# Second casts on GpSimd, one product for dt and C, a rebuilt head, and the mixing at the start of a tile

### What is the reference?

```python
xn = layernorm(layernorm(x)) * ln_w + ln_b
proj = xn @ w_xproj
dtr, B, C = proj[..., :64], proj[..., 64:128], proj[..., 128:]
delta = softplus(dtr @ w_dt + b_dt)
A = -exp(A_log)
def step(h, inp):                      # over the 512 tokens of a sequence
    dt, bt, xt, ct = inp
    h = exp(dt[..., None] * A) * h + (dt * xt)[..., None] * bt[:, None, :]
    return h, einsum('bdn,bn->bd', h, ct)
x = x + (y + layernorm(x) * Dp) @ w_out
s = layernorm(x) @ Win + bin_          # 64 values a token
h = relu(s[..., None] * W1 + b1)       # 16 hidden values for each of them
x = x + (einsum('btmh,mh->btm', h, W2) + b2) @ Wout + bout
```

### Which lines change?

- The middle parts of delta and dx, and u - 1 of the softplus, are made on GpSimd instead of ScalarE. On GpSimd the two subtractions and the cast between them now follow one another.
- The rows of dt and of C come from one product of 128 columns. C's copy is 64 rows, and both placings in c_cols read these rows.
- x_hat, made by ScalarE, is gone: GpSimd makes a diagonal of the reciprocal root, and TensorE multiplies x with it as it turns it. x_ln is made with scalar_tensor_tensor in place of tensor_scalar.
- The mixing of a tile (and the addition of x behind it) moves from slots 14 and 15 to slot 0 of the next step, and the feed-forward pieces move two slots later. The turn of x moves from slot 7 to 8, the projection from 12 to 13, and most others follow.
- Head: the sync engine has a list of its own for the first three steps, GpSimd zeroes in pieces of 1,024 values and in another order, A's parts have room of their own (in `hidden`), and of the eight copies of the first inputs VectorE takes four.

```diff
-    STATS_X, NORM_X, MAKE_HAT, TURN_X, SCALE_X = 0, 2, 5, 7, 8
-    PROJECT_DT_B, B_REST, B_MIDDLE, B_LAST, PROJECT_C, SUM_DT, TAKE_T = 12, 11, 13, 12, 14, 15, 15
+    STATS_X, NORM_X, TURN_X, SCALE_X = 0, 2, 8, 9
+    PROJECT, B_REST, B_MIDDLE, B_LAST, SUM_DT, TAKE_T = 13, 12, 15, 15, 15, 15
     EXP_T, SUM_U, LN_U, RECIP_U, TURN_DX_FIRST, TURN_DX = 0, 1, 2, 3, 4, 9
-    DX_REST, DX_MIDDLE, DELTA_FIRST, DELTA_MIDDLE = 8, 12, 8, 11
-    FIRST_INPUTS = (3, 3, 4, 5, 7, 9, 11, 12)
+    DX_REST, DELTA_FIRST = 9, 8
+    FIRST_INPUTS = (4, 4, 5, 6, 8, 9, 11, 12)
...
+    MIX_LATER = 2
     TURN_X1, COPY_X1, SUM_S, HIDDEN = 4, 4, 5, (5, 6, 7, 8)
     SUM_G, BIAS_G, SUM_F, ADD_X1 = (9, 10), 10, 12, 11
...
+        def mix_tile(st, slot):
+            if slot == 0 and 2 <= st.r <= TILES:
+                return -2
+            return -1 if st.r == TILES and slot == LAST_MIX else None
+        def ffn_slot(st, slot):
+            return slot - MIX_LATER if st.r < TILES else slot
...
         def softplus_rest_of_u(eng, st):
             eng.wait_ge(*st.of(u_made, OLD))
+            eng.tensor_scalar(sp_c[:, :, :], sp_u[:, :, :], -1.0, None, ALU.add).then_inc(softplus_steps.handle, 1)
+            eng.wait_ge(*st.of(softplus_steps, OLD, 1))
             eng.tensor_tensor(sp_c[:, :, :], sp_c[:, :, :], sp_e[:, :, :], ALU.subtract)\
                .then_inc(softplus_steps.handle, 1)
...
+        def rest_of_delta(eng, st):
+            eng.wait_ge(*st.of(delta_cast, OLD))
             eng.wait_ge(*st.of(softplus_steps, OLD))
             eng.tensor_tensor(sp_t[:, :, :], sp_t[:, :, :], delta_parts[:, 0, :, :], ALU.subtract)\
                .then_inc(delta_rest.handle, 1)
...
             eng.wait_ge(*st.of(delta_rest, OLD, 1))
+            eng.tensor_copy(delta_parts[:, 1, :, :], sp_t[:, :, :]).then_inc(delta_rest.handle, 1)
+            eng.wait_ge(*st.of(delta_rest, OLD, 2))
             eng.tensor_tensor(delta_parts[:, 2, :, :], sp_t[:, :, :], delta_parts[:, 1, :, :], ALU.subtract)\
                .then_inc(delta_rest.handle, 1)
...
+        def rest_of_dx(eng, st):
             eng.wait_ge(*st.of(dx_rest, OLD))
+            eng.tensor_copy(dx_parts[:, :, 1, :], dx_tok[:, :, :]).then_inc(dx_last.handle, 1)
+            eng.wait_ge(*st.of(dx_last, OLD, 1))
             eng.tensor_tensor(dx_parts[:, :, 2, :], dx_tok[:, :, :], dx_parts[:, :, 1, :], ALU.subtract)\
...
-                    pe.wait_ge(*st.of(hat_made, LEAD))
+                    pe.wait_ge(*st.of(root_placed, LEAD))
                     pe.wait_ge(*st.of(z_made, 0, -1))
                     pe.wait_ge(*st.of(t_taken, LEAD - 1))
                     for h in range(H2):
                         pe.transpose(tr_ps[:, h * P:(h + 1) * P], x_ln[:, h * P:(h + 1) * P], ident[:, :])
                     for h in range(H2):
-                        last = pe.transpose(tr_ps[:, (2 + h) * P:(3 + h) * P], x_hat[:, h * P:(h + 1) * P],
-                                            ident[:, :])
+                        last = mm(tr_ps[:, (2 + h) * P:(3 + h) * P], x_ln[:, h * P:(h + 1) * P], root_diag[:, :],
+                                  start=True, stop=True)
                     last.then_inc(x_turned.handle, 1)
...
-                if slot == PROJECT_DT_B and is_tile(r + LEAD):
-                    pe.wait_ge(*st.of(x_scaled, LEAD))
+                if slot == PROJECT and is_tile(r + LEAD):
+                    pe.wait_ge(*st.of(x_scaled, LEAD, H2))
                     pe.wait_ge(*st.of(dx_rest, LEAD - 1))
+                    xn = xn_t[:, (r + LEAD) % 2, :, :]
                     for h in range(H2):
-                        last = mm(proj_ps[0:RANK, 0:P], wx_sb[:, h, 0:RANK], xn_t[:, (r + LEAD) % 2, h, :],
-                                  start=(h == 0), stop=(h == H2 - 1))
+                        mm(proj_ps[:, 0:P], wx_sb[:, h, 0:RANK + NS], xn[:, h, :], start=(h == 0), stop=(h == H2 - 1))
                     for h in range(H2):
-                        last = mm(b_in_psum(), xn_t[:, (r + LEAD) % 2, h, :], wx_sb[:, h, RANK:RANK + NS],
-                                  start=(h == 0), stop=(h == H2 - 1))
-                    last.then_inc(projected.handle, 1)
-                if slot == PROJECT_C and is_tile(r + LEAD):
-                    pe.wait_ge(*st.of(b_rest, LEAD))
-                    pe.wait_ge(*st.of(proj_copied, LEAD, 1))
-                    for h in range(H2):
-                        last = mm(proj_ps[:, 2 * P:3 * P], wc_sb[:, h, :], xn_t[:, (r + LEAD) % 2, h, :],
+                        last = mm(b_in_psum(), xn[:, h, :], wx_sb[:, h, RANK + NS:RANK + 2 * NS],
                                   start=(h == 0), stop=(h == H2 - 1))
                     last.then_inc(projected.handle, 1)
...
             def finish(st, slot):
                 r = st.r
...
+                tile = mix_tile(st, slot)
+                if tile is not None:
+                    pe.wait_ge(*st.of(z_made, tile))
+                    if slot == 0:
+                        pe.wait_ge(*st.of(out_made, tile - 1))
+                    else:
+                        pe.wait_ge(*st.of(decay_made, tile))
+                    for h in range(H2):
+                        last = mm(post_of(st, tile)[:, 0:D], z_t[:, h, :], wout_sb[:, h, :],
                                   start=(h == 0), stop=(h == H2 - 1))
-                        if h == H2 - 1:
-                            last.then_inc(mixed.handle, 1)
+                    last.then_inc(mixed.handle, 1)
                 if not is_tile(r - 2):
                     return
-                post = post_of(st, -2)
+                post, slot = post_of(st, -2), ffn_slot(st, slot)
...
                         for unit in first_units(st, slot):
-                            place_input(st, 1, unit, first_input_ps(unit))
+                            if unit % 2 == 0:
+                                place_input(st, 1, unit, first_input_ps(unit))
...
-                            act.wait_ge(*st.of(u_made, LEAD - 1, 1))
-                            act.activation(sp_c[:, :, :], sp_u[:, :, :], ACT.Identity, bias=minus_one[:, :])\
-                               .then_inc(u_made.handle, 1)
...
                     if slot == (dx_slot(st) + 1 if first_of_all(st) else DELTA_FIRST):
-                        act.wait_ge(*st.of(softplus_steps, OLD, 4))
+                        act.wait_ge(*st.of(softplus_steps, OLD, 5))
                         act.wait_ge(*st.of(delta_written, OLD - 1))
                         act.activation(delta_parts[:, 0, :, :], sp_t[:, :, :], ACT.Copy).then_inc(delta_cast.handle, 1)
-                    if slot == (dx_slot(st) + 2 if first_of_all(st) else DELTA_MIDDLE):
-                        act.wait_ge(*st.of(delta_rest, OLD, 1))
-                        act.activation(delta_parts[:, 1, :, :], sp_t[:, :, :], ACT.Copy).then_inc(delta_cast.handle, 1)
                     if slot == dx_slot(st):
                         act.wait_ge(*st.of(dx_turned, OLD))
                         act.wait_ge(*st.of(dx_written, OLD - 1))
                         act.activation(by_row_groups(dx_parts[:, :, 0, :]), dx_in_psum(), ACT.Copy)\
                            .then_inc(dx_cast.handle, 1)
-                    if slot == (dx_slot(st) + 1 if first_of_all(st) else DX_MIDDLE):
-                        act.wait_ge(*st.of(dx_rest, OLD))
-                        act.activation(dx_parts[:, :, 1, :], dx_tok[:, :, :], ACT.Copy).then_inc(dx_cast.handle, 1)
                 if not is_tile(st.r + LEAD):
                     return
-                if slot == MAKE_HAT:
-                    act.wait_ge(*st.of(normed, LEAD))
-                    act.wait_ge(*st.of(x_turned, LEAD - 1))
-                    act.activation(x_hat[:, :], x_ln[:, :], ACT.Copy, scale=rstd[:, 1, 1:2])\
-                       .then_inc(hat_made.handle, 1)
...
                 if slot == SCALE_X:
...
                     for h in range(H2):
-                        act.activation(xd_t[:, (st.r + LEAD) % RING, h, :], tr_ps[:, h * P:(h + 1) * P],
-                                       ACT.Copy, scale=by_half[:, 2, h:h + 1]).then_inc(x_scaled.handle, 1)
-                    for h in range(H2):
                         act.activation(xn_t[:, (st.r + LEAD) % 2, h, :], tr_ps[:, (2 + h) * P:(3 + h) * P],
                                        ACT.Identity, bias=by_half[:, 1, h:h + 1], scale=by_half[:, 0, h:h + 1])\
                            .then_inc(x_scaled.handle, 1)
-                if slot == PROJECT_DT_B:
-                    act.wait_ge(*st.of(projected, LEAD, 1))
+                    for h in range(H2):
+                        act.activation(xd_t[:, (st.r + LEAD) % RING, h, :], tr_ps[:, h * P:(h + 1) * P],
+                                       ACT.Copy, scale=by_half[:, 2, h:h + 1]).then_inc(x_scaled.handle, 1)
+                if slot == PROJECT:
+                    act.wait_ge(*st.of(projected, LEAD))
```

(127 more changed lines are left out.)

101 lines of the change are left out of this document (40 added, 61 removed).

### What did one profiled run look like?

How to read it: one execution, slowest core, us unless ns; L and a number is a source line. 1 busy time by engine, 2 the same in 40 slices (tenths; PEclk the granted TensorE clock), 3 DMA queues, 4 the chain that set the end, 5 groups by cost and what they waited for, 6 DMA issues and landing times.

```text
span 799.7 us, 17038 instructions; the slowest of 8 cores (796.0 to 799.7 us)
## 1 busy us (share of the span) xinstructions
PE 665.6 (83%) x6592; PEld 345.0 (43%) x6592; DVE 698.2 (87%) x579; ACT 673.4 (84%) x1058; POOL 435.7 (54%) x261
## 2 busy tenths in 40 slices
PE   0437788889898888989898888989898889899895
PEld 0313444445444444535344444545344444444464
DVE  8416999998989899998989999998989999999991
ACT  1358898899998989899898989899898989898933
POOL 6304647392946648292855649293765749431310
PEclk9996899999999999999999999999999999999997
DMA  2222212221212222221222222211212222221000
GB/s 68 78 77 55 77 44 82 46 69 52 61 60 63 65 56 78 56 67 54 58 63 63 70 53 75 58 60 56 62 60 63 71 52 68 56 62 43 23 15 14
DMA packets 72145, 47.01 MB, mean 59 GB/s; under 512 B 56057, under 2 KB 62522, under 8 KB 71994
## 3 DMA queue, kind: packets, MB, share of 16 engines
q1 hardware_dynamic: 72066, 45.93, 20.4%
HBM read 34.18 MB, written 11.73 MB: 57 GB/s over the span
## 4 chain that ended last, share of the span: by engine, by line
DVE 42%; ACT 22%; issue 16%; PE 15%; SPq 2%; DMA 2%; ACTq 0%; POOL 0%; DVEq 0%; POOLq 0%
DVE state L968 35%; ACT state L757 7%; PE y_ps L622 6%; ACT decay L769 5%; ACT hidden L900 4%; PE input_ps L583 3%; PE exponent_ps L570 3%; DVE x_ln L1036 2%; DMA b_parts<-b_parts_sb 1%; DVE stats L1059 1%; ACT c_cols L822 1%; ACT xn_t L859 1%; ACT dx_parts_sb L843 1%; DVE dx_tok L1010 1%; DVE x L1056 1%
## 5 line engine op out<-in xcount | busy, mean ns | idle before, releaser
L968 DVE TENSOR_TENSOR_SCAN state<-decay,state 128x1040 f32<-128x1040 f32 x256 | 609.7, 2420 | 7.1 <-ACT decay L769 3.6
L757 ACT ACTIVATE state<-input_ps 128x1024 f32<-128x1024 f32 x252 | 282.0, 1119 | 55.8 <-PE input_ps L583 52.9
L622 PE MATMUL y_ps<-state,c_cols 128*32 128x128 f32 x3968 | 281.2, 411 | 37.6 <-DVE y_tok L984 35.2
L769 ACT ACTIVATE decay<-exponent_ps 128x1024 f32<-128x1024 f32 x252 | 263.2, 1045 | 4.5 <-PE exponent_ps L570 3.9
L570 PE MATMUL exponent_ps<-delta_rows,a_rows 128*128 128x256 bf16 x1008 | 156.1, 278 | 41.1 <-ACT decay L769 40.6
L622 PEld LDWEIGHTS y_ps<-state,c_cols 128*32 128x32 f32 x3968 | 124.3, 119 | 122.9 <-issue 91.3
L583 PE MATMUL input_ps<-dx_rows,b_rows 128*128 128x512 bf16 x504 | 155.8, 391 | 2.5 <-ACT state L757 2.5
L570 PEld LDWEIGHTS exponent_ps<-delta_rows,a_rows 128*128 128x128 bf16 x1008 | 86.8, 99 | 118.9 <-ACT decay L769 95.0
L1101 POOL COPY state<-state 128x64 f32<-128x64 f32 x56 | 49.0, 882 | 153.6 <-DVE state L968 153.6
L583 PEld LDWEIGHTS input_ps<-dx_rows,b_rows 128*128 128x128 bf16 x504 | 29.3, 98 | 112.3 <-issue 80.5
L377 POOL TENSOR_TENSOR delta_parts_sb<-sp_t,delta_parts_sb 128x256 bf16<-128x256 f32 x15 | 30.0, 2003 | 83.6 <-ACT delta_parts_sb L835 83.6
(11 more groups left out here) (129 smaller groups left out, 588.6 us busy)
## 6 DMA issues: line engine op xcount, KB each, us to landing
b_rows<-b_parts SPq DMA_DIRECT2D x128, 72.0 KB
dx_rows<-dx_parts SPq DMA_DIRECT2D x128, 72.0 KB
delta_rows<-delta_parts SPq DMA_DIRECT2D x256, 36.0 KB
b_parts<-b_parts_sb SPq DMA_DIRECT2D x64, 48.0 KB, 1.9
dx_parts<-dx_parts_sb SPq DMA_DIRECT2D x64, 48.0 KB, 2.0
delta_parts<-delta_parts_sb SPq DMA_DIRECT2D x32, 96.0 KB, 2.2
x_in<-in_x SPq DMA_DIRECT2D x16, 128.0 KB, 2.2
x_res<-in_x SPq DMA_DIRECT2D x16, 128.0 KB, 2.2
```

The source lines that it names most:

```text
L622: last = mm(y_ps[32 * g:32 * g + 32, 0:P], c_cols[:, kp, t, :], state[:, kp, :, 1 + G * (2 * s + n) + g], start=(s == 0 and n == 0), stop= ...
L757: act.activation(state[:, (k + 1) % 2, :, 1 + 2 * G * s:1 + 2 * G * (s + 1)], filled[:, :].rearrange("p (t d) -> p d t", t=2 * G), ACT.Cop ...
L769: act.activation(decay[:, s % 4, :, 1:W], exponent_of(st, k, s)[:, :].rearrange("p (d t) -> p d t", t=TC), ACT.Exp).then_inc(decay_made.ha ...
L968: dve.tensor_tensor_scan(stretch, decay[:, s % 4, :, :].rearrange("p d t -> p (d t)"), stretch, 0.0, ALU.mult, ALU.add).then_inc(scanned.h ...
```

### What were the times without the change?

| | before |
|---|---|
| time, median of three (us) | 802.07 (801.71 to 802.35) |
| the profiled execution's own time (us) | 801.48 |
| its span, slowest core (us) | 799.7 |
| TensorE, matmuls (us busy) | 665.6 (83%) |
| VectorE (us busy) | 698.2 (87%) |
| ScalarE (us busy) | 673.4 (84%) |
| GpSimd (us busy) | 435.7 (54%) |
| VectorE's scans, 256 (us) | 609.7 |
| granted TensorE clock, cores | 0.976 to 0.983 |

### Did it help?

Slower: a run takes 9.7% more time than it did.

| | before | after |
|---|---|---|
| time, median (us) | 801.97 (4 runs) | 881.18 (4 runs, 876.69 to 882.86) |
| ratio | 1 | 1.0975, 95% interval 1.0952 to 1.0998 |
| span of the profiled execution (us) | 799.7 | 881.0 |
| first and last scan begin (us) | 68.2, 775.6 | 55.6, 855.3 |
| granted TensorE clock, cores | 0.976 to 0.983 | 0.916 to 0.936 |

The account below looks back on a forecast made before the run. VectorE was taken to bound the kernel from the first scan on. From 802 us, the head's -14 and the tiles' +6 gave 794 us, range 772 to 818.

Parts of the forecast that it names:

- a shorter head: Before the first scan: x_ln down to about 0.5 us gives 10 us, halving the input copies some 4; together about -14 us.
- the cost of a tile: Each tile: VectorE waits some 2 us at the second chunk; net of idle time gained, +0.4 us, over 15 tiles +6 us.
- The way to the other side: Late carry also holds back ScalarE and TensorE: 1.6 us a tile net, +24 us over 15, ending at 812; slower 0.32.
- The idle time ahead of dx_tok: VectorE's idling of 1.60 us in a tile; casting the middle parts later, dx_tok behind slot 9, should remove most of it.
- the 2.4 us of slack: Kernel before, chunk 1: time from the carry's row at 356.64 to the scan needing it at 359.10, about 2.4 us.
- the carry's wait: VectorE at a tile's second chunk waits some 2 us for GpSimd's carry, behind ten operations instead of eight and later mixing.

### Why was the prediction wrong?

The forecast was 794 us, 772 to 818, from a shorter head (-14 us) and tiles that cost 0.4 us more each (+6 us). The kernel took 881.18 us.

**The main cause.** The change moves the feed-forward pieces two slots later, so y_out of a tile is made at slot 13. The sync engine issues the store of y_out ahead of the load of the next tile's delta_rows (delta spread over the partitions, which TensorE needs for the exponents), in one list worked in order. So the load was issued 0.46 us behind the store and landed too late: TensorE stood 4.4 us in the tile looked at, and 61.2 us in all, 58 of it at the start of 13 tiles, waiting for it; VectorE idled 37.7 us ahead of the copy of y and 23.2 us ahead of scans. With the store put one place later in that list and nothing else touched, the changed kernel took 815.81 us: 65 us came back, both waits of VectorE were gone, and TensorE no longer waited at the start of a tile. With the move alone made in the kernel before, it took 890.76 us against 801.52, and the two waits were there (39.1 and 23.9 us). That is the cause shown from both sides.

**The step that failed** is the cost of a tile: "net of the idle time gained, +0.4 us a tile, over 15 tiles +6 us". The stretch from the first scan to the last grew by 92.3 us, 6.2 a tile. What the forecast put at nothing, without a reason, is TensorE's wait for the load of delta_rows: 61.2 us. The sum counted the move of the mixing only as a later start of GpSimd's list. It did not follow the feed-forward pieces that move with it to their last one, the store, and it left out the sync engine's list. The way to the other side (812 us, by a late carry) also looked only at the engines that calculate.

**What held, and what was luck.** The head was forecast 14 us shorter, 10 of them from x_ln: x_ln fell from 10.43 to 0.49 us, and the first scan came 12.6 us earlier. That the new instruction or the zeroing in pieces did this is not shown: GpSimd now makes its diagonal first and begins the zeroing at 7.33, behind the end of x_ln at 6.86. The idle time ahead of dx_tok went from 26.6 to 1.2 us, as forecast with 1.60 a tile. For the carry about 2 us a tile were forecast, and VectorE waited 31.1 us for it in 14 places, 2.2 each. But the 2.4 us of slack behind that forecast were counted from the start of the carry. Its row (356.64, 2.59 us) holds two copies, and the first, which the scan at 359.10 needs, ended at 358.96: 0.1 us was left.

With the mixing and the feed-forward pieces back in their old slots, and everything else as changed, the kernel took 795.70 us, against 802.76 for the kernel before on the same chip. There the first scan came 14.4 us earlier and the stretch of the scans grew by 7.6 us, close to the forecast's -14 and +6. That is luck in part: the forecast put some of the carry's wait down to the later mixing, and it is 26.5 us here without it; against it stand the waits ahead of dx_tok (26.6 to 1.2 us) and of b_tok (25.2 to 6.0), and the second of these the forecast did not name.

**What the three casts on GpSimd are worth.** Before the runs the carry's wait was put down to them, so that making them on ScalarE again should have saved time. With the three casts back on ScalarE, on top of the mixing back, the carry's wait fell only from 26.5 to 15.4 us, the wait for ScalarE ahead of b_tok rose from 6.0 to 23.6, and the time was 793.45 us, within the noise of 795.70. With the store moved, taking them back gave 3 us (815.81 to 812.95 us), clear of the noise. So these casts mostly move a wait from one engine to another, and in these runs moving them to GpSimd gained nothing. What makes the 15.4 us that stay is open; the kernel before had 0.2.

**What is left open.** With the store moved, the kernel is still 20 us slower than with the mixing back. The traces put this at b_tok (29.4 against 6.0 us of waiting for ScalarE). ScalarE itself waited 32.9 against 6.8 us for GpSimd at the first cast of delta, whose list starts only behind the mixing, which suggests a chain. But that does not settle it: with the mixing and the casts back ScalarE waited 1.7 us at that cast, and VectorE still 23.6 us at b_tok. No run isolated the cause of these 20 us.

### What carries over to other kernels?

When a piece moves to a later slot, follow everything that moves with it to its last consumer, and look there at which list that consumer stands in and what stands behind it: a store that waits at the head of an in-order list of transfers delays every load behind it. The timeline of the transfer-issuing engine, before the change, shows how much room there is: here, in a tile of the kernel before, the load was issued right behind the store, 5.73 us ahead of the next tile's first exponents (372.57 to 378.30). The load takes about 4.8 us to land, so some 0.9 us were to spare, and two of the 16 slots of a tile of 45.4 us are 5.7 us. Put loads that the next tile needs ahead of stores whose landing nothing needs soon.

### What did the runs show of the hardware?

- GpSimd's operations beside VectorE's scans take about a scan's time: one subtraction took 2.62 us in a stretch of scans, and the next, an addition of the same size, 0.73 us while VectorE stood still waiting for the carry. So a wait of VectorE for GpSimd shortens itself. The Trainium skill, "SBUF — State Buffer", section "SBUF: two separate sides", says that VectorE's operations with two SBUF inputs and GpSimd's operations that read SBUF take turns at a shared pair of ports, each for a whole instruction; the trace agrees with 2.62 against 0.73 us.
- A wait of TensorE can be followed by a slow stretch. Behind 4.4 us of waiting the granted clock was 0.50 (1.2 GHz) over the next 5 us, and four exponent products took 1.01 us in place of 0.62. With the store moved the clock was 1.00 around a tile's start. Over the whole execution the cores' mean was 0.916 to 0.936 with the wait and 0.954 to 0.984 with the store moved.
- Zeroing in pieces keeps short what VectorE's operations lose beside it. Before, x_ln took 10.43 us and ended at 16.40, right behind a GpSimd zeroing of 6.92 us in one piece (16.25). After, a cast of 128x64 values on VectorE took 0.20 us ahead of the zeroing and 0.64 to 0.81 us beside pieces of 0.93 us each (eight in 7.42 us).
